# Attention by pairs of heads: the order of score units, turns back and statistics

**Profiler page.** How to read it: one execution, slowest core, us unless ns; L and a number is a source line. 1 busy time by engine, 2 the same in 40 slices (tenths; PEclk the granted TensorE clock), 3 DMA queues, 4 the chain that set the end, 5 groups by cost and what they waited for, 6 DMA issues and landing times. The chain is left out here.

```text
span 13311.9 us, 232541 instructions
## 1 busy us (share of the span) xinstructions
PE 13073.4 (98%) x75912; PEld 11002.0 (83%) x75912; DVE 11188.8 (84%) x14394; ACT 8262.6 (62%) x10982; POOL 4846.0 (36%) x4383
## 2 busy tenths in 40 slices
PE   8999899999998999999999999899999999999999
PEld 7999877777776777777777777699999999999999
DVE  7777577777776888888888888699999999999999
ACT  6888644444445777777777777555555555555555
POOL 1000122222223666666666666433233333323332
PEclk9999999999999999999999999899999999999999
DMA  7999888888885555555555555445445444544443
GB/s 220 282 282 280 260 284 281 283 284 287 278 282 176 137 141 144 144 142 134 138 136 140 144 144 142 131 111 130 128 112 130 129 114 127 130 128 113 130 129 88
DMA packets 1791298, 2327.47 MB, mean 175 GB/s; under 512 B 44032, under 2 KB 1546880, under 8 KB 1741056
## 3 DMA queue, kind: packets, MB, share of 16 engines
q1 hardware_dynamic: 1704960, 1839.90, 45.2%
q0 software_dynamic: 86016, 484.84, 16.4%
HBM read 1507.15 MB, written 817.40 MB: 175 GB/s over the span
## 5 line engine op out<-in xcount | busy, mean ns | idle before, releaser
L77 PE MATMUL e_ps<-e_xh,e_th 128*128 128x480 f32 (+7 forms) x8640 | 2946.3, 341 | 19.3 <-DVE e_xl L1563 19.3
L79 PE MATMUL e_ps<-e_xh,e_tl 128*128 128x480 f32 (+7 forms) x8640 | 2954.9, 342 | 0.0
L78 PE MATMUL e_ps<-e_xl,e_th 128*128 128x480 f32 (+7 forms) x8640 | 2948.0, 341 | 0.0
L1156 DVE TENSOR_REDUCE c_nmax<-c_ps_s 128x2 f32<-128x512 f32 x2048 | 1405.2, 686 | 760.5 <-PE c_ps_s L1011 708.8
L1116 ACT ACTIVATE c_prob<-c_ps_s,c_nmax 128x256 f32<-128x256 f32 x4096 | 1714.2, 471 | 411.5 <-DVE c_nmax L1156 377.4
L1504 POOL TENSOR_TENSOR e_g<-e_t 128x3777 f32<-128x3777 f32 x192 | 1246.0, 6490 | 1460.8 <-DVE e_xl L1563 1404.2
L77 PEld LDWEIGHTS e_ps<-e_xh,e_th 128*128 128x128 f32 x8640 | 1621.5, 188 | 104.0 <-DVE e_xl L1563 19.9
L78 PEld LDWEIGHTS e_ps<-e_xl,e_th 128*128 128x128 f32 x8640 | 1623.7, 188 | 86.6
L79 PEld LDWEIGHTS e_ps<-e_xh,e_tl 128*128 128x128 f32 x8640 | 1622.1, 188 | 80.6
L1534 ACT ACTIVATE e_th<-e_g 128x1920 fp32r<-128x1920 f32 x384 | 1582.4, 4121 | 3.0
L1569 DVE TENSOR_TENSOR e_tl<-e_g,e_th 128x1920 fp32r<-128x1920 f32 x384 | 1524.1, 3969 | 7.6 <-ACT e_th L1534 3.8
(11 more groups left out here) (156 smaller groups left out, 27564.1 us busy)
## 6 DMA issues: line engine op xcount, KB each, us to landing
e_t<-kpad POOLq DMA_DIRECT2D x384, 944.8 KB, 10.5
b_t<-in_w POOLq DMA_DIRECT2D x1152, 96.0 KB, 6.0
q<-a_tok SPq DMA_DIRECT2D x32, 3072.0 KB, 17.6
k<-a_tok SPq DMA_DIRECT2D x64, 1536.0 KB, 9.9
v<-a_tok SPq DMA_DIRECT2D x32, 3072.0 KB, 18.2
b_raw_v<-v SPq DMA_DIRECT2D x24, 4096.0 KB, 30.1
b_raw_q<-q SPq DMA_DIRECT2D x24, 4096.0 KB, 18.3
b_raw_k<-k SPq DMA_DIRECT2D x24, 4096.0 KB, 32.2
```

The costliest lines, as they stand in the source:

```text
L77: pe.matmul(out, w_hi, x_hi, start=start, stop=False)
L78: pe.matmul(out, w_hi, x_lo, start=False, stop=False)
L79: return pe.matmul(out, w_lo, x_hi, start=False, stop=stop)
L1156: dve.tensor_reduce(nmax[:, h, :], ps_s[:, h % 2, :].rearrange("p (b t) -> p b t", b=2), AX.X, ALU.max, negate=True).then_inc(maxed, 1)
```

**Starting point.**

| what | value |
|---|---|
| time, median of 3 (lowest to highest) | 13321.97 us (13319.42 to 13325.76) |
| the profiled execution's own time | 13313.61 us |
| its span | 13311.9 us |
| busy over the span | PE 98%, PEld 83%, DVE 84%, ACT 62%, POOL 36% |
| busy in 5500 to 6000 us, all in attention | PE 495.94, PEld 359.64, DVE 409.59, ACT 378.93, POOL 303.22 us of 500 |
| granted TensorE clock there | 1.00 |
| mean of one, 5500 to 8500 us | maximum 686 ns, copy of probabilities on DVE 680, lower part of k 684, of q 680, division 557, reciprocal 197 ns |

**Computes.**

```python
q, k = im2cswin(conv2d(q, w_q5, ...) + cape), im2cswin(conv2d(k, w_k5, ...) + cape)
attn = jnp.einsum('whqd,whkd->whqk', q * SCALE, k)
attn = jax.nn.softmax(attn, axis=-1)
out = jnp.einsum('whqk,whkd->whqd', attn, vw)
x = x + windows2img(out, H_SP, W_SP, H, W) + cape
# then _gn(x) for layer 1: mean and variance of each group, and x + conv55(_gn(x))
```

**Change tried.** PE issues the two score units of a half window one after the other, then the turn back of an earlier pair of heads, then the product with v, then the two transposes of probabilities, then (first half) the transpose of q and k. The turn back of pair 0 moves half a window later. ACT and DVE get the same work in another order: DVE takes the two maxima in a row with the two halves of `lower_k` around them, and the statistics of one window (5 or 6 `bn_stats`) are issued as two and then the rest. No operation is added or taken away.

```diff
--- before.py
+++ after.py
@@ -1048,23 +1048,24 @@
                 m.then_inc(backed, 1)
 
             def window(n, p, first, ahead):
-                for u in range(4):
-                    if u < 2:
-                        score(n, u + 2, p)
-                    elif ahead >= 1:
-                        score(n + 1, u - 2, 1 - p)
-                    turn_probs(n, u)
-                    if u == 0 and not first:
+
+
+                for two in range(2):
+                    for u in range(2):
+                        if two == 0:
+                            score(n, u + 2, p)
+                        elif ahead >= 1:
+                            score(n + 1, u, 1 - p)
+                    if not first:
+                        turn_back(n - 1, two)
+                    if two == 1:
+                        weigh(n, 0, p)
+                    elif not first:
                         weigh(n - 1, 1, 1 - p)
-                    if u == 1:
-                        if not first:
-                            turn_back(n - 1, 1)
-                        if ahead >= 2:
-                            turn(n + 2, p)
-                    if u == 2:
-                        weigh(n, 0, p)
-                    if u == 3:
-                        turn_back(n, 0)
+                    for u in range(2):
+                        turn_probs(n, 2 * two + u)
+                    if two == 0 and ahead >= 2:
+                        turn(n + 2, p)
 
             pe.wait_ge(id_landed, 16)
             pe.sem_inc(probs_turned, 4)
@@ -1081,6 +1082,7 @@
                 window(n + 1, 1, False, 2)
             window(WINDOWS - 2, 0, False, 1)
             window(WINDOWS - 1, 1, False, 0)
+            turn_back(WINDOWS - 1, 0)
             weigh(WINDOWS - 1, 1, 1)
             turn_back(WINDOWS - 1, 1)
 
@@ -1117,21 +1119,22 @@
                                    bias=nmax[:, h, b:b + 1]).then_inc(expd, 1)
 
             def window(n, p, ahead, first=False):
-                for h in range(HEADS):
-                    if h == 1 and not first:
-                        take_out(n * 2 - 1)
-                    if h == 3:
-                        take_out(n * 2)
-                    if h == 2 and ahead >= 2:
-                        upper_q(n + 2, p)
-                    if h % 2:
-                        take_probs(n, h)
-                    if h < 2:
-                        exps(n, h + 2)
-                    elif ahead >= 1:
-                        exps(n + 1, h - 2)
-                    if h >= 2 and ahead >= 2:
-                        upper_k(n + 2, p, h - 2)
+                exps(n, 2)
+                if not first:
+                    take_out(n * 2 - 1)
+                exps(n, 3)
+                take_probs(n, 1)
+                if ahead >= 2:
+                    upper_q(n + 2, p)
+                    upper_k(n + 2, p, 0)
+                if ahead >= 1:
+                    exps(n + 1, 0)
+                take_out(n * 2)
+                if ahead >= 1:
+                    exps(n + 1, 1)
+                take_probs(n, 3)
+                if ahead >= 2:
+                    upper_k(n + 2, p, 1)
 
             for n in range(2):
                 upper_q(n, n)
@@ -1184,39 +1187,41 @@
                                   view(flat, 0, [[HP, 2 * HEADS], [1, HD]]),
                                   view(rden[p][:, :], 0, [[1, 2 * HEADS], [0, HD]]), ALU.mult).then_inc(scaled, 1)
 
-            def statistics(i, h, k):
-
-                if k == 0:
+            def statistics(i, h, k, some=(0, 6)):
+
+                if k == 0 and some[0] == 0:
                     dve.wait_ge(x1_made, i * 16 + ((h + 1) * HW + 2))
                     dve.wait_ge(st_stored[h], i * 16 + 16)
-                for g in range(k * NORM_GROUPS // PARTS, (k + 1) * NORM_GROUPS // PARTS):
+                for g in list(range(k * NORM_GROUPS // PARTS, (k + 1) * NORM_GROUPS // PARTS))[some[0]:some[1]]:
                     m = dve.bn_stats(st[h][:, g * 6:g * 6 + 6], x1t[h][:, g * PER_NORM * WH:(g + 1) * PER_NORM * WH])
-                if k == PARTS - 1:
+                if k == PARTS - 1 and some[1] == 6:
                     m.then_inc(bn_done, 1)
 
             def image(i, first, last):
                 for w in range(2 * HW):
                     n, p = i * 16 + w, w % 2
                     end = last and w + 1 == 2 * HW
-                    for h in range(HEADS):
-                        if h < 2:
-                            rowmax(n, h + 2)
-                        elif not end:
-                            rowmax(n + 1, h - 2)
-                        if h % 2 == 0:
-                            take_probs(n, h)
-                        if h == 0 and not end:
-                            for e in range(2):
-                                lower_k(n + 1, 1 - p, e)
-                        if h == 2 and not (first and w == 0):
-                            scale(n - 1, 1 - p)
-                        if h == 2 and not (last and w + 2 >= 2 * HW):
-                            lower_q(n + 2, p)
-
-                        if h == 3 and w >= HW + 2:
-                            statistics(i, 0, w - HW - 2)
-                        elif h == 3 and 2 <= w < HW and not first:
-                            statistics(i - 1, 1, w - 2)
+
+                    part = (i, 0, w - HW - 2) if w >= HW + 2 else (i - 1, 1, w - 2) if 2 <= w < HW and not first else None
+                    if not end:
+                        lower_k(n + 1, 1 - p, 0)
+                    rowmax(n, 2)
+                    rowmax(n, 3)
+                    if not end:
+                        lower_k(n + 1, 1 - p, 1)
+                    take_probs(n, 0)
+                    if part:
+                        statistics(*part, (0, 2))
+                    if not end:
+                        rowmax(n + 1, 0)
+                        rowmax(n + 1, 1)
+                    if not (first and w == 0):
+                        scale(n - 1, 1 - p)
+                    take_probs(n, 2)
+                    if not (last and w + 2 >= 2 * HW):
+                        lower_q(n + 2, p)
+                    if part:
+                        statistics(*part, (2, 6))
 
             dve.sem_inc(probs_sb[0], 1)
             dve.sem_inc(probs_sb[1], 1)
```

**Outcome.** The edit cost 1.0% of the run time.

The changed kernel takes 13460.15 us (median, 13454.17 to 13463.05). The kernel before, timed beside it, takes 13320.69 us. The ratio is 1.0103, with a 95% interval of 1.0091 to 1.0116: slower by 139 us. The profiled span after is 13461.4 us.

A forecast was written before the change was run, and what follows sets the result against it. The prediction took TensorE to bound attention. From 13322 us it took 102 us for saved score-unit entries and added 20 us for new waits: 13240 us, with a range of 13155 to 13330 us.

The forecast's parts named there:

- TensorE bounds, and only its own list counts: Attention, 8.55 us a window: TensorE's first score matmul idles 0.5 us in 3000, so only shortening or stalling its list counts.
- The second of two score units saves its entry, 102 us: TensorE's score units: an entry costs 0.10 us, two of four go in each of 512 windows, 102 us less.
- VectorE's list comes out just in time: VectorE, first new score to lower k's end in windows with statistics: just in time; 0.04 us a window, 20 us, taken back.
- The way to a slower end: VectorE bounds 12 of 16 windows through a loop of transpose, score, maxima, division, copy, statistics: 8.8 us, 13390 us; slower 0.12.
- ScalarE has 0.4 us of slack: ScalarE's copy of the product, now between two exponentials: about 0.4 us of slack, estimated from the order of the lists.

**Why the prediction was wrong.**

The prediction said 13240 us, faster, in a range of 13155 to 13330 us. It measured 13460 us.

- **The main cause.** The change closes a ring over TensorE and VectorE that is longer than TensorE's own list: a chain that starts at one instruction, goes through both engines and is back at it one window later. TensorE transposes probabilities only behind both score units, the turn back and the product with v. VectorE copies them and comes to the last half of the lower part of k (the last reader of the buffer that the transpose of q and k fills) only behind the lower part of q, the rest of the statistics and two maxima. TensorE transposes the next q and k only behind that. Read in the trace: 4.43 us on TensorE and 4.33 us on VectorE, 8.76 us a window with 5 statistics, where the kernel before had 8.32 to 8.67 us. Shown by moving only VectorE's work: with five of a window's statistics taken out of the ring the kernel took 13276.9 us (170 us less), with all of them in it 13565.08 us (116 us more). The distance of two windows moved by 0.16 us for each statistic.
- **TensorE bounds, and only its own list counts.** True of the kernel before: 0.5 us of waits ahead of score matmuls in 3000 us. I carried it over to the changed order, where it no longer held. TensorE's busy time fell from 496 to 476 us in 500.
- **The second of two score units saves its entry, 102 us.** The mechanism held: the first matmul of a unit holds up the next by 0.23 us behind another unit, and by 0.31 to 0.34 us behind other work. The four such steps of a window fell from 1.32 to 1.10 us, 0.22 us, where 0.20 us was forecast. With the ring opened (five statistics ahead of the maxima, both halves of the lower part of k ahead of theirs) the same TensorE order took 13201.25 us, 108 us less than the kernel before. That run moves VectorE's order too, so its agreement with 102 us may be luck in part: it isn't a measurement of the entries alone.
- **The step that failed: VectorE's list comes out just in time, so new waits cost 0.04 us a window, 20 us.** I added up VectorE's list at its durations, from a new score on, and left out that it must wait in that list for probabilities that TensorE now transposes late. In the trace VectorE waits 0.51 us for them, and from its copy of them it needs 4.33 us until the transpose of q and k is free, 0.38 us longer than TensorE has other work. So TensorE waits 0.38 us with 5 statistics and 0.54 us with 6, in 11 distances of an image, and about 2 us at the image's end. The 11 distances alone add 3.47 us x 31 = 107 us. These waits and the end eat the gain and 139 us more.
- **The way to a slower end, a VectorE loop of 8.8 us and 13390 us, at a chance of 0.12.** Its direction came true and its mechanism in part: a loop through VectorE's statistics and maxima does set the period. But it went over the division and no product, and called VectorE the bound. The real one goes over the product and the copy of the transposed probabilities, half of it is TensorE's, and VectorE is 82% busy. So that 8.8 us agrees with 8.76 and 8.92 us is partly luck. From 13390 to 13460 us: the distances with statistics grew by 0.32 us and not 0.25 us (22 us), those without gave back 0.17 us and not 0.2 us (3 us), and the two at each image's end grew by 1.51 us where the sum has 0.05 us for them (45 us). Of the 1.51 us, 0.33 us is what such a window with six statistics loses without a jump too, 0.65 us is TensorE's clock, which fell behind 13 of 29 waits of about 2 us (granted 0.57 for 4 us, 1.55 us each), and the rest is a longer wait at VectorE's jump.
- **ScalarE has 0.4 us of slack.** Nothing speaks against it: ScalarE waited 0.40 us a window for the product (134.4 us in 3000), and with its copy of the product moved behind the exponentials the wait fell to 1.1 us while the kernel took 13445 us, 4 us less, not clear of the noise. The size of the slack wasn't measured.

What stays open: what bounds the 8.17 us a window of the fastest run, how much of its gain is the entries alone, why TensorE's clock falls behind some waits of 2 us and not behind others, and what the later turn back does by itself.

**What to carry to other kernels.**

When engines run in program order over two-deep buffers, check a reordering by following rings: start at one instruction, go through every engine until you are back at it one iteration later, and add up durations. The longest such sum is the least that an iteration can take, even when no engine in it is full; and when it is opened, look for the next one: with both halves of the lower part of k ahead of the maxima 78 us came back and not the forecast 200 us, since the statistics sat in a second ring too. Side work (here statistics) belongs where its engine waits, and not between two links of the ring: there each statistic cost its 0.16 us a window in full. And look at what its end releases: with all statistics ahead of the maxima the last ones ended some 4 us earlier at an image's end, bulk loads went ahead of a loop's jump, and the kernel took 13471.8 us, so all that the ring had given was lost.

**What the hardware showed that I had not expected.**

- At a loop's jump back VectorE stood for 1.2 to 1.4 us in the kernel before and for 7 to 9 us where 1.5 MB loads were under way. In all eight kernels it resumed 1.9 to 2.3 us behind a packet of the instruction queue, which under the loads came 5 to 7 us into the pause.
- A wait of about 2 us on TensorE was enough for its granted clock to be mostly at 1.2 GHz for the next 4 us (0.57), in the changed kernel behind 13 of 29 such waits. Behind waits of 0.33 us in the kernel before, and of up to 1.0 us with both halves of the lower part of k ahead of the maxima, it never fell; behind those of 7 to 9 us it always did.
- The first matmul of a score unit holds up the next by 0.31 to 0.34 us after other work and by 0.23 us after another score unit. The cause of the 0.1 us wasn't isolated.
